# L2 attention of a gated stack: the order of a batch's jobs on TensorE, ScalarE and VectorE

### Which function is being tuned?

```python
q = x @ Wq                                   # x: normalised, (32, 128, 128)
xc = jnp.concatenate((mem, x), axis=1)       # 77 + 128 = 205 keys
kv = xc @ Wkv
k, v = jnp.split(kv, 2, axis=-1)
q, k, v = (to_heads(q), to_heads(k), to_heads(v))
dots = jnp.einsum('bhid,bhjd->bhij', q, k) * scale
mask = j_idx > i_idx + mem_len
dots = jnp.where(mask[None, None], -jnp.inf, dots)
attn = jax.nn.softmax(dots, axis=-1)
out = jnp.einsum('bhij,bhjd->bhid', attn, v)
return out.transpose(0, 2, 1, 3).reshape(b, n, dim) @ Wout + bout
...
x = x + jnp.tanh(g_xattn[2]) * _L2_xattn_ref(_layernorm(x, axis=-1), ctx_1024, ...)
```

### What was edited?

Inside a pass of the loop, five jobs of TensorE change places. The first transpose of batch i - 1 (`tokens_first`) moves ahead of the keys-first scores of the tokens. The FIRST job moves from between units 1 and 2 of the scores to between units 2 and 3, and the second transpose (`transpose_o`) goes there too, between the FIRST and the SECOND job. The output projection moves from the end of the pass to just behind unit 3. ScalarE and VectorE have their lists reordered to match: the copies of FIRST jobs go behind the exponential of the tokens, `copy_ot` ahead of the copy of vx, `divide` ahead of unit 2's maximum, the writing of the token keys (`mask_k`) between the maxima of units 2 and 3, and `residual` ahead of `less_maximum`. No instruction is added, removed or resized.

```diff
@@ tensor: between scores(i + 1, 1) and the end of the pass
-                if p in FIRST:
-                    project(FIRST[p], n)
+                if 0 <= i - 1:
+                    tokens_first(i - 1)
                 if 0 <= i < B:
                     keys_first_tokens(i)
                 if 0 <= i + 1 < B:
                     scores(i + 1, 2)
+                if p in FIRST:
+                    project(FIRST[p], n)
                 if 0 <= i - 1:
-                    tokens_first(i - 1)
+                    transpose_o(i - 1)
                 if p in SECOND:
                     project(SECOND[p], n)
                 if 0 <= i + 1 < B:
                     scores(i + 1, 3)
                 if 0 <= i - 1:
-                    transpose_o(i - 1)
+                    project_o(i - 1)
                 if 0 <= i + 1 < B:
                     transpose_low(i + 1)
                 if 1 <= i + 2 < B:
                     scores(i + 2, 0)
                 if p in THIRD:
                     project(THIRD[p], n)
-                if 0 <= i - 1:
-                    project_o(i - 1)
@@ scalar
+                if 0 <= i < B:
+                    exponential(i, ptx, S, 2 * i + 2)
                 if p == 0:
                     copy_x(n)
                 if p == 3:
                     copy_q(n, 1)
-                if 0 <= i < B:
-                    exponential(i, ptx, S, 2 * i + 2)
+                if 0 <= i - 1:
+                    copy_ot(i - 1)
                 if p == 3:
                     copy_v(n, vx, "vx", S)
-                if 0 <= i - 1:
-                    copy_ot(i - 1)
@@ vector
-                if p in (1, 2):
-                    mask_k(n, p - 1, ("kxa", "kxb")[p - 1], SC, S)
+                if 0 <= i - 1:
+                    divide(i - 1)
                 if p == 1 and n + 1 < GROUPS:
                     norm_stats(n + 1)
                 if 0 <= i + 1 < B:
                     maximum(i + 1, 2)
-                if 0 <= i - 1:
-                    divide(i - 1)
+                if p in (1, 2):
+                    mask_k(n, p - 1, ("kxa", "kxb")[p - 1], SC, S)
                 if 0 <= i + 1 < B:
                     maximum(i + 1, 3)
+                if 0 <= i - 1:
+                    residual(i - 1)
                 if 0 <= i + 1 < B:
                     less_maximum(i + 1)
                 if 1 <= i + 2 < B:
                     maximum(i + 2, 0)
                 if p in (0, 1):
                     mask_k(n, p, ("kca", "kcb")[p], 0, SC)
-                if 0 <= i - 1:
-                    residual(i - 1)
```

### Where does the old version spend its time?

How to read it: one execution, slowest core, us unless ns; L and a number is a source line. 1 busy time by engine, 2 the same in 40 slices (tenths; PEclk the granted TensorE clock), 3 DMA queues, 4 the chain that set the end, 5 groups by cost and what they waited for, 6 DMA issues and landing times. The chain is left out here.

```text
span 2930.9 us, 48991 instructions
## 1 busy us (share of the span) xinstructions
PE 2434.5 (83%) x18522; PEld 1697.5 (58%) x18594; DVE 1634.2 (56%) x4551; ACT 1257.8 (43%) x2498; POOL 567.7 (19%) x682
## 2 busy tenths in 40 slices
PE   5999999599898998988999996999988454888462
PEld 2777777477777777776665662455545222566341
DVE  4999999445445454447555653444443794444401
ACT  3767666345554455535332321333333452443130
POOL 2444444000000000002000004222121113210324
PEclk9999999799999999999999995999999555999576
DMA  2000000200000000010000000000000002000122
GB/s 80 4 3 3 2 3 1 96 1 0 0 0 0 0 0 0 0 48 13 1 1 0 0 1 11 2 1 2 2 2 2 1 0 65 2 2 2 42 63 68
DMA packets 36031, 38.23 MB, mean 13 GB/s; under 512 B 5488, under 2 KB 29872, under 8 KB 35248
## 3 DMA queue, kind: packets, MB, share of 16 engines
q1 hardware_dynamic: 28160, 23.34, 2.5%
q10 hardware_dynamic: 5680, 8.75, 0.9%
q0 software_dynamic: 2048, 4.20, 0.5%
HBM read 27.88 MB, written 8.39 MB: 12 GB/s over the span
## 5 line engine op out<-in xcount | busy, mean ns | idle before, releaser
L133 POOL TENSOR_TENSOR f_rstd<-f_var,minus_half 128x1 f32<-128x1 f32 (+1 forms) x136 | 79.2, 600 | 1042.8 <-DVE f_var L115 817.2
L1574 DVE TENSOR_REDUCE a_low<-a_s 128x4 f32<-128x820 f32 x128 | 129.4, 1011 | 250.5 <-PE a_s L1294 250.5
L755 DVE SCALAR_TENSOR_TENSOR f_hh<-f_ps,f_bu,f_hg 128x256 f32<-128x256 f32 x256 | 111.3, 479 | 166.6 <-ACT f_hg L639 166.6
L639 ACT ACTIVATE f_hg<-f_ps,f_bg 128x256 f32<-128x256 f32 x256 | 106.9, 471 | 206.8 <-PE f_ps L581 206.7
L1049 ACT ACTIVATE f_silu<-f_up 128x512 f32<-128x512 f32 x128 | 76.5, 597 | 237.0 <-PE f_up L997 236.8
L1125 DVE TENSOR_TENSOR f_hid<-f_silu,f_up 128x512 f32<-128x512 f32 x128 | 87.8, 687 | 116.6 <-ACT f_silu L1049 109.5
L590 PE MATMUL f_ps<-f_hh,f_wd 128*128 128x256 f32 x512 | 133.0, 382 | 16.4 <-DVE f_hh L755 16.4
L996 PE MATMUL f_up<-f_xt,f1w_w 128*128 128x512 f32 x256 | 135.3, 611 | 8.9 <-DVE f_hid L1125 8.7
L1006 PEld LDWEIGHTS f_y<-f1w_w,f_hid 128*128 128x128 f32 x1024 | 123.1, 192 | 26.8 <-issue 26.8
L581 PE MATMUL f_ps<-f_sl_all,f_wg 128*128 128x256 f32 x512 | 133.0, 382 | 5.8 <-ACT f_t_all L635 5.8
L997 PE MATMUL f_up<-f_xt,f1w_w 128*128 128x512 f32 x256 | 133.3, 603 | 0.0
(11 more groups left out here) (448 smaller groups left out, 6007.9 us busy)
## 6 DMA issues: line engine op xcount, KB each, us to landing
f1w_w<-in_L_ffn_W ACTq DMA_DIRECT2D x3, 1024.0 KB, 8.2
a_c<-in_ctx SPq DMA_DIRECT2D x64, 38.5 KB
f_wg<-in_L_ffn_Wg SPq DMA_DIRECT2D x1, 2048.0 KB, 9.3
f_wu<-in_L_ffn_Wu SPq DMA_DIRECT2D x1, 2048.0 KB, 13.7
f3w_w<-in_L_ffn_w ACTq DMA_DIRECT2D x1, 2048.0 KB, 8.3
f_rows_in<-f_zeros SPq DMA_DIRECT2D x4, 512.0 KB, 4.0
f_rows<-f_rows_in SPq DMA_DIRECT2D x8, 256.0 KB, 5.1
f_rows_out<-f_rows SPq DMA_DIRECT2D x8, 256.0 KB, 2.3
```

The costliest lines, as they stand in the source:

```text
L133: pool.tensor_tensor(out, in_, m.minus_half[0:in_.shape[0], 0:n], ALU.pow).then_inc(done, 1)
L639: ge = act.activation(hg[e % 2][:, c, :], gate_ps[e % 2][:, c, :], ACT.Gelu, bias=bg[:, e, c:c + 1])
L755: mul = dve.scalar_tensor_tensor(hh[k][:, c, :], up_ps[k][:, c, :], bu[:, e, c:c + 1], hg[k][:, c, :], ALU.add, ALU.mult)
L1574: dve.tensor_reduce(low_g, s_ps[:, :, 0:2 * SK].rearrange("p g (j n) -> p g j n", j=PAIR), AX.X, ALU.max, negate=True).then_inc(s.mx, 1)
```

### How fast was the old version?

| | |
|---|---|
| time, median of 3 | 2934.99 us |
| the profiled execution: its own time / its span | 2932.61 us / 2930.9 us |
| granted TensorE clock, mean over the span | 0.903 |
| TensorE matmul busy | 2434.5 us (83%) |
| VectorE busy | 1634.2 us (56%) |
| ScalarE busy | 1257.8 us (43%) |
| GpSimd busy | 567.7 us (19%) |
| scores of this stage (L1294), first and last start | 1793.5 us and 2265.7 us |
| granted clock in 1800:1900, 1900:2000, 2000:2100, 2100:2200 | 0.81, 0.95, 0.91, 1.00 |

### What was predicted before the run?

TensorE was taken to set the pace, with one hole per pass waiting on VectorE. Sum: 22.3 - 3 + 4.5 - 6 - 2 = about 16 us gained of 2935; predicted 2920 us, range 2909 to 2932.

### Did it help?

The edit saved 0.77% of the run time.

The changed kernel takes 2910.41 us against 2933.61 us of the kernel before, both medians of four: 23.2 us less, a ratio of 0.9923 with a 95% interval of 0.9906 to 0.9941. Measured once more, in another series: 2910.26 us (median of 4) against 2930.74 us (median of 7), ratio 0.9931 (0.9914 to 0.9947). The first trace of the changed kernel is of the slowest of its four executions (2918.4 us, span 2916.7 us); the second is of one that took 2913.61 us (span 2911.9 us).

What follows compares the result with a forecast made beforehand.

Steps and rivals of the forecast that it cites:

- the new collision: Pass p = 3: query projection and vx share bank `front`; TensorE waits for ScalarE's copy, about 0.7 us in 8 groups, 6 us.
- The hole between units 2 and 3: TensorE's wait for VectorE's maximum of unit 2: FIRST job and short transpose fill it; of 22.3 us about 3 stay.
- The projection and the residual out of the end of the pass: Output projection and residual leave the pass end; mixing v no longer waits for the residual: 4.5 us gained.
- The later writing of token keys: On VectorE, ahead of unit 3's maximum in two passes of four; may delay it 0.1 or 0.2 us, some 2 us together.
- The strongest other side: Key writes and p = 3 copy delay unit 3 by 1.5 us or more, costing 36 us; about 2948 us; slower chance 0.06.

### Why was the prediction right, and where it was not?

**The time and the direction.** Forecast were 2920 us, within 2909 to 2932 us, and a gain of 16 us; measured were 2910.41 us and 23.2 us. That lies inside the range but near its lower end. The main cause is idle time of TensorE in each pass of the loop, which the new order fills with jobs that had to be done anyway. There are two such holes. Ahead of unit 3 of the scores TensorE waits for VectorE's maximum of unit 2, and a front projection and a transpose now stand there; behind unit 3 it waits for that unit's maximum, and the output projection now stands there. At full clock a group of four batches took 58.24 us before, 57.19 us with only the first hole filled, and 56.03 us with both. The idle time had a second price: it let the granted clock fall from 2.4 to 1.2 GHz in four groups of five, and the change removes that too in the middle of the stage. Over five groups, by one trace of each kernel, 11.05 us of the gain are shorter waits and 8.7 us are clock.

That the total came so near is in part luck. The terms of the forecast, as the waits of the two kernels give them, come to 14.0 us for the first hole, 1.9 us lost where 4.5 us were to be gained, and 4.0 us lost to the new collision: 8.1 us instead of 16. (The waits of before are somewhat too small for this, since slower matmuls behind a dip cover a wait.) The second hole adds 3.5 us, and most of the rest lies with the clock; neither was in the sum.

**The hole between units 2 and 3: right.** The claim was that about 1.19 us between two units are free, that a 1.12 us projection and a transpose fill them, and that of 22.3 us of waiting about 3 us stay. The mechanism is shown: no idle time is left there in three passes of four, 0.42 us in the one with the transpose of x. 8.3 us stayed, not 3: the passes with the transpose of x are the 3 us that were forecast (seven times 0.42 us), but the last four passes have no front projection to put there and still wait about 0.86 us each, and the first passes of the stage wait too.

**The projection and the residual out of the end of the pass: the saving was put in the wrong place.** The claim was that mixing v no longer waits for the residual, 4.5 us, since the row names the residual as the releaser. It named the wrong one in one pass of four. Timeline of the kernel before, pass p = 1:

```profile
2131.80 2.14 POOL L1533 TENSOR_SCALAR_AFFINE_SELECT a_ptx<-a_ptx 128x1024 f32<-128x1024 f32 x2
...
2133.00 0.34 DVE L1599 SCALAR_TENSOR_TENSOR x_res<-a_tail,tg,x_res 128x128 f32<-128x128 f32 x1
...
2134.04 0.64 PE L1346 MATMUL a_tail<-a_ptc,a_vc 128*32 128x128 f32 x16 [1.05 <-DVE x_res L1599]
```

The residual ended at 2133.34 us, 0.70 us before the matmul; GpSimd's causal cut of the probabilities ended at 2133.94 us, 0.10 us before it. In the changed kernel that cut ends at 2063.89 us and the matmul starts at 2063.99 us, after 1.27 us of waiting; the wait did not go away.

```profile
2061.75 2.14 POOL L1533 TENSOR_SCALAR_AFFINE_SELECT a_ptx<-a_ptx 128x1024 f32<-128x1024 f32 x2
...
2063.99 0.64 PE L1346 MATMUL a_tail<-a_ptc,a_vc 128*32 128x128 f32 x16 [1.27 <-issue]
```

In all, mixing v waits 6.4 us now against 4.5 us before, since before only two of these passes with p = 1 ran at full clock and showed the wait. GpSimd does this cut behind the normalisation of the next group, in its own order. Only the 0.40 us in the pass with p = 0 went away. What the move was worth besides: the output projection fills a second hole, behind unit 3, where the transpose of the maxima waits. That wait (11.0 us before, 7.5 us after) was in no term of the forecast; with projection and residual put back at the end of the pass it grew from 1.1 to 1.9 us a group, the group from 56.03 to 57.19 us, and the kernel took 2927.02 us, so that over two thirds of the gain were gone. The forecast had 19.3 us in the first hole and 4.5 us here. The runs show two parts of about one size: at full clock the first hole is worth 1.05 us in a group and this move on top of it 1.16 us, and the new order without this move gained 7.3 us. With projection and residual earlier and nothing else, but with the projection behind the transpose of the maxima, the kernel gained 12.2 us by the median of ten runs; the scores of its stage were 8.3 us shorter in its trace.

**The clock: missing.** The sum was made of waits only, though the granted clock of this stage was known to be below full (0.81 to 0.95 in three stretches of 100 us). With two thrown-away matmuls in the hole of the kernel before, no wait removed and the group as long as ever (58.26 us), the dips vanished and the time fell to 2920.08 us, 14.2 us. With one pass of four of the changed kernel put back in its old order, the dips came back in four groups of five, and the kernel took 2922.68 us. An idle time of 1.12 us of TensorE in this loop can cost about 3 us on top of itself, because what follows runs at 1.2 GHz for about 10 us.

**The new collision: right, and somewhat smaller.** In the pass with p = 3 two jobs follow each other on one bank, and the second waits for ScalarE's copy of the first. Expected were 0.7 us in 8 groups, 6 us; measured were 0.57 us in 7 passes, 4.0 us.

**The later writing of token keys: not seen.** It was to delay unit 3's maximum by 0.1 or 0.2 us in two passes of four, 2 us in all. The transpose behind that maximum waits about 0.26 us in every pass, with that writing and without it. With projection and residual put back at the end of the pass, the matmuls ahead of the transpose do wait 0.38 us for the writing, but the transpose then waits less, and the sum is 0.73 us with it and 0.74 us without.

**The strongest other side** was that these two would hold unit 3 back by 1.5 us in three passes of four and end at 2948 us. Nothing of that size appeared.

**Also not seen: the start of the stage.** The first group of four batches lasts 62.5 to 65.0 us in all four traces with the new order whole in pass p = 1 or with only its tail undone (the changed kernel twice, with fillers, and with the projection put back), at granted clocks of 0.86 to 0.89. In the four traces with the old order in that pass it lasts 57.1 to 61.5 us. So the change seems to give back some 3 to 5 us of clock there, taking its excess over the full-clock group (7.8 and 6.5 us in its two traces, 3.25 us before). Why the clock comes up later was not tried, and that the order is the reason is not shown.

What stays open is the exact split of the 23.2 us. The waits are 2.21 us in each group at full clock; the fillers put what the dips cost the kernel before at 14.2 us; and with fillers in both orders the new one was still ahead, by 11.1 us in time and by 7.5 us if each is taken against the kernel before of its own series.

### What carries over to other kernels?

List every wait that the pacing engine has in one pass, not only the longest, and ask for each independent job in which of these holes it is worth most: here an output projection of under 0.5 us, put back with its residual from behind unit 3 to the end of the pass, made the kernel 16.6 us slower. When the granted clock is under full in a stage with TensorE over 90% busy, look at what stands ahead of each dip; a few idle tenths may be priced at several times their length, and fillers in the hole are a cheap way to measure that. When a row names a releaser, compare its end with the start of the waiting instruction: 0.1 us fits a hand-over, 0.7 us does not, and then another engine is the one.

### What did the hardware show that was not expected?

A hole of 1.12 us in a loop that is 90% busy was enough for the clock to fall, but not each time: in the kernel before, one group of five kept the full clock with the same holes, and so did two groups of five with projection and residual moved alone. Two matmuls of together about 0.4 us in that hole, which left 0.69 us of it idle, kept the clock up in every group of that trace.

A dip need not cost anything. With projection and residual moved alone, two groups with a granted clock of 0.97 lasted 57.77 us, as long as one at 1.00: in that pass the mixing of v waits for GpSimd's cut in any case (1.03 us in a group at full clock), and GpSimd keeps its own time.
